# Another order of the products in each slot of a software-pipelined graph attention

## The edit

In each slot TensorE makes query/key product 1 first, then the context product; before, context came first. The projection stays last, so between the values product of a slot and product 1 of the next there is now the projection alone. ScalarE copies product 1 before it copies x, and the values before product 0. VectorE handles product 1 before the first masked maximum, makes the second and third masked maxima together, transposes the probabilities before the low part of product 0, and transposes x at the end of the slot. GpSimd makes the low part of x behind the residual's input and the edge bias. The filling of the pipeline uses the same slot functions; the written-out tail is as before. In the diff, `s.before()` is the slot before s.

```diff
--- before.py
+++ after.py
@@ -348,12 +348,12 @@
                 nc.gpsimd.tensor_tensor(p, p, r, ALU.mult).then_inc(probs_done, 1)
 
             def slot(s):
-                if s.has(4):
-                    xt_low(s)
                 if s.has(0):
                     x_and_bias(s)
                 if s.has(1):
                     edges(s)
+                if s.has(4):
+                    xt_low(s)
                 if s.before().has(-2):
                     pt_low(s.before())
                 if s.before().has(-4):
@@ -451,10 +451,10 @@
                                      bias=shift[:, h:h + 1]).then_inc(normed_done, 1)
 
             def slot(s):
+                if s.qk():
+                    qk_high(s, 1)
                 if s.has(4):
                     xt_high(s)
-                if s.qk():
-                    qk_high(s, 1)
                 if s.before().has(-3):
                     ctx_high(s.before())
                 if s.before().has(-2):
@@ -463,9 +463,10 @@
                     exps(s, 0)
                 if s.qk():
                     qk_high(s, 2)
-                    qk_high(s, 0)
                 if s.has(1):
                     v_high(s)
+                if s.qk():
+                    qk_high(s, 0)
                 if s.has(0):
                     exps(s, 1)
                     exps(s, 2)
@@ -621,30 +622,29 @@
                 if s.before().has(-4):
                     residual(s.before())
                     statistics(s.before())
+                if s.qk():
+                    qk_low(s, 1)
+                if s.before().has(-4):
+                    mean_and_var(s.before())
                 if s.has(0):
                     masked_max(s, 0)
-                if s.qk():
-                    qk_low(s, 1)
                 if s.before().has(-3):
                     ctx_low(s.before())
                 if s.has(0):
                     masked_max(s, 1)
-                if s.before().has(-4):
-                    mean_and_var(s.before())
-                if s.has(5):
-                    x_turned(s)
+                    masked_max(s, 2)
                 if s.qk():
                     qk_low(s, 2)
-                if s.has(0):
-                    masked_max(s, 2)
                 if s.has(1):
                     v_low(s)
+                if s.has(-1):
+                    probs_turned(s)
                 if s.qk():
                     qk_low(s, 0)
                 if s.has(0):
                     inverse_sums(s)
-                if s.has(-1):
-                    probs_turned(s)
+                if s.has(5):
+                    x_turned(s)
 
             for s in SLOTS:
                 if s.n == -3:
@@ -798,10 +798,10 @@
                                          for c in range(CH)]).then_inc(proj_done, 1)
 
             def slot(s):
+                if s.qk():
+                    qk_products(s, 1)
                 if s.before().has(-3):
                     context(s.before())
-                if s.qk():
-                    qk_products(s, 1)
                 if s.has(0):
                     scores(s)
                 if s.qk():
```

## The computation

```python
q = _heads(x @ Wq + bq)
k = _heads(x @ Wk + bk)
v = _heads(x @ Wv + bv)
scores = jnp.einsum('bhqd,bhkd->bhqk', q, k) / np.sqrt(64)
probs = jax.nn.softmax(scores + jnp.where(adj, 0.0, -9e15)[:, None], axis=-1)
ctx = jnp.einsum('bhqk,bhkd->bhqd', probs, v)      # heads joined to 384 columns
y = ctx @ Wf + bf
out = _layernorm(x + y, axis=-1)                   # x: (128, 128, 384)
```

## Baseline

| | before |
|---|---|
| time, median of three | 1108.38 us |
| the profiled execution's own time | 1108.2 us |
| its span in the profile | 1106.4 us |
| TensorE (PE) busy | 1072.1 us, 97% |
| VectorE (DVE) busy | 990.6 us, 90% |
| ScalarE (ACT) busy | 987.0 us, 89% |
| GpSimd (POOL) busy | 849.9 us, 77% |
| chain that ended last | PE 95% |

### Profiler output for the unedited kernel

How to read it: one execution, slowest core, us unless ns; L and a number is a source line. 1 busy time by engine, 2 the same in 40 slices (tenths; PEclk the granted TensorE clock), 3 DMA queues, 4 the chain that set the end, 5 groups by cost and what they waited for, 6 DMA issues and landing times.

```text
span 1106.4 us, 26079 instructions
## 1 busy us (share of the span) xinstructions
PE 1072.1 (97%) x8082; PEld 1068.0 (97%) x8082; DVE 990.6 (90%) x3287; ACT 987.0 (89%) x2885; POOL 849.9 (77%) x1027
## 2 busy tenths in 40 slices
PE   3899999999999999999999999999999999999996
PEld 3799999999999999999999999999999999999996
DVE  5789999999999999999999999999999999999987
ACT  3689999999999999999999999999999999999985
POOL 2478778778778778778778778778778778788775
PEclk9999999999999999999999999999999999999999
DMA  9155556655546555556555556555556555556442
GB/s 194 54 153 162 172 160 173 181 169 166 170 158 185 167 171 164 164 166 176 174 174 163 168 163 182 167 174 163 167 164 180 168 174 163 167 164 175 145 144 101
DMA packets 216827, 180.99 MB, mean 164 GB/s; under 512 B 101616, under 2 KB 200560, under 8 KB 216688
## 3 DMA queue, kind: packets, MB, share of 16 engines
q1 hardware_dynamic: 215344, 179.12, 55.5%
q10 hardware_dynamic: 1344, 0.20, 0.2%
HBM read 104.53 MB, written 74.71 MB: 162 GB/s over the span
## 4 chain that ended last, share of the span: by engine, by line
PE 95%; POOL 1%; issue 1%; ACT 1%; SPq 1%; DVE 1%; DMA 0%; POOLq 0%; ACTq 0%
PE b_ps L721 10%; PE b_ps L722 10%; PE b_ps L723 10%; PE ac_ps L721 8%; PE ac_ps L723 8%; PE ac_ps L722 8%; PE o_ps L723 6%; PE o_ps L722 6%; PE o_ps L721 6%; PE pc_ps L721 4%; PE pc_ps L722 4%; PE pc_ps L723 4%; PE sc_ps L721 4%; PE sc_ps L723 4%; PE sc_ps L722 4%
## 5 line engine op out<-in xcount | busy, mean ns | idle before, releaser
L348 POOL TENSOR_TENSOR probs<-probs,prob_inv 128x768 f32<-128x768 f32 x128 | 188.5, 1472 | 163.6 <-DVE prob_inv L618 163.6
L409 ACT ACTIVATE probs<-neg_scores,neg_max 128x128 f32<-128x128 f32 x768 | 299.6, 392 | 4.5 <-DVE neg_max L562 2.8
L325 POOL TENSOR_TENSOR pt_lo<-pt,pt_hi 128x768 fp32r<-128x768 f32 x126 | 233.0, 1849 | 12.8 <-ACT pt_hi L402 3.0
L562 DVE CUSTOM_DVE_ANT_0 neg_scores<-sc_ps,edge_bias 128x128 f32<-128x128 f32 x768 | 191.2, 286 | 27.5 <-PE sc_ps L723 21.3
L309 POOL TENSOR_TENSOR xt_lo<-xt,xt_hi 128x384 fp32r<-128x384 f32 x128 | 132.7, 1037 | 24.8 <-ACT xt_hi L396 24.8
L409 ACT ACTIVATION_READ_ACCUMULATOR probs<-neg_scores,neg_max 128x1 f32 x768 | 144.5, 188 | 0.0
L606 DVE TENSOR_TENSOR ctx_lo<-pc_ps,ctx_hi 64x384 fp32r<-64x384 f32 x250 | 138.3, 553 | 4.6 <-ACT ctx_hi L438 1.0
L595 DVE SCALAR_TENSOR_TENSOR k_lo<-ac_ps,bk_col,k_hi 64x256 fp32r<-64x256 f32 x256 | 123.3, 482 | 20.4 <-ACT k_hi L427 18.4
L320 POOL TENSOR_TENSOR x_bf<-x_in,out_bias 128x384 f32<-128x384 f32 x128 | 132.2, 1032 | 1.9 <-DVE resid L542 1.3
L427 ACT ACTIVATE k_hi<-ac_ps,bk_col 64x256 fp32r<-64x256 f32 x256 | 120.5, 471 | 12.7 <-PE ac_ps L723 3.7
L721 PE MATMUL b_ps<-wv_hi,xt_hi 128*128 128x384 f32 x384 | 128.8, 335 | 0.0
(11 more groups left out here) (104 smaller groups left out, 3927.5 us busy)
## 6 DMA issues: line engine op xcount, KB each, us to landing
moved<-turned SPq DMA_DIRECT2D x126, 384.0 KB, 2.6
pt<-moved SPq DMA_DIRECT2D x504, 96.0 KB, 2.2
x_quad<-in_x_dram SPq DMA_DIRECT2D x128, 192.0 KB, 3.8
x_in<-in_x_dram SPq DMA_DIRECT2D x128, 192.0 KB, 2.5
out_dram<-normed SPq DMA_DIRECT2D x128, 192.0 KB, 2.3
adj_in<-in_adj_dram SPq DMA_DIRECT2D x128, 16.0 KB, 2.2
stage_q<-in_L_gnn_Wq_dram SPq DMA_DIRECT2D x4, 144.0 KB, 3.3
stage_k<-in_L_gnn_Wk_dram SPq DMA_DIRECT2D x4, 144.0 KB, 4.9
```

The costliest lines, as they stand in the source:

```text
L325: nc.gpsimd.tensor_tensor(pt_lo[:, r, :].rearrange("k (h a j) -> k h a j", h=HEADS, a=QUADS), pt[:, at, :].rearrange("k (a h j) -> k h a j ...
L348: nc.gpsimd.tensor_tensor(p, p, r, ALU.mult).then_inc(probs_done, 1)
L409: last = nc.scalar.activation(probs[:, s.half(0), cols], neg_scores[:, cols], ACT.Exp, scale=-1.0, bias=neg_max[:, s.half(0), h:h + 1], ac ...
L562: last = nc.vector.tensor_tensor_reduce(out=neg_scores[:, cols], in0=sc_ps[:, cols], in1=edge_bias[:, s.half(0), :], scale=-1.0, scalar=FL ...
```

## Timing with the edit

Run time stayed within half a per cent, up by 0.26%.

| | before | after |
|---|---|---|
| time, median of 17 runs each | 1107.99 us (1107.0 to 1109.61) | 1110.69 us (1109.44 to 1113.05) |
| the profiled execution's own time | 1108.2 us | 1109.88 us |
| its span in the profile | 1106.4 us | 1108.1 us |
| TensorE busy | 1072.1 us | 1074.7 us |
| TensorE weight loads (PEld) busy | 1068.0 us | 1061.4 us |

The ratio is 1.0026 with a 95% interval of 1.0019 to 1.0032: 2.7 us slower. The mean slot is the distance of the first values matmuls of successive slots, taken from the timeline's starts.

The account below looks back on a forecast made before the run. The prediction took TensorE, busy for 97% of the span, to bound the kernel. Steady slots summed to 0, the start to at most half a microsecond either way, giving 1109 us, range 1099 to 1119.

Parts of the forecast that it names:

- likeliest case: Whole kernel: time within 0.2% of the kernel before, chance 0.48; faster had 0.24, slower 0.28.
- the change removes no steady wait: TensorE, steady slots: no matrix product is taken away and no steady wait exists to remove; the change can only make one.
- the chain from v_hi to product 1: Slot boundary: from v_hi copy's start to the next product into b_ps takes 1.21 us, leaving 0.2 us to spare.
- ScalarE and VectorE should be free: Slot boundary: the new orders of v_hi and v_lo should keep both engines free; both have some 10% idle time.
- the slow matmul pitch: First 18 matmuls of a slot: 0.118 us each stays behind the projection; all at 0.113 would give 10 us, 1099 us.
- The strongest way to the other side: Slot boundary: late v_hi or v_lo uses up 0.2 us; TensorE waits some 0.1 us in 124 slots, about 1121 us.
- At most half a microsecond either way at the start: Start of the kernel, outside the steady slots: a gain or loss of at most half a microsecond.
- both signs: Steady slots: faster matmuls could gain up to 10 us; a late v_hi or v_lo could lose time, to about 1121 us.
- Its sum for the steady slots: Steady slots: context gains 1.06 us for its own waits, scores keep their place, so the change in time is 0.

## Afterwards

### Why the prediction was right in its range and wrong in its likeliest case

The main cause of the measured outcome, 1110.69 us against 1107.99, is a late release of query/key product 1 at every second slot boundary. The values and product 1 of the next slot use the same place in PSUM (b_ps), so product 1 has to wait until ScalarE and VectorE have made the copies v_hi and v_lo of the values. Between the two only the projection is left, 1.56 us. In even slots (those whose product 2 is a q) VectorE still makes the low part of query/key product 2 when it could begin v_lo, so v_lo starts 0.17 us later than in odd slots. TensorE then loses 0.02 us before product 1 and 0.08 us behind its first matmul. Moving v_lo ahead of that one operation, and nothing else, removed all these stalls and took the kernel from 1110.69 to 1103.32 us. With TensorE's order alone put back it took 1107.62 us, so the loss comes only with TensorE's new order; the new orders of the other engines alone cost nothing, and without them TensorE's new order costs 20.6 us. In the changed kernel the stalls cost about 6 us and a faster context product returns 3.

Point by point:

- That the change removes no steady wait, because there is none, and can only make one. Right. In the kernel before, v_lo made 0.26 us earlier in even slots left the time at 1107.99 us.
- That the chain from v_hi to product 1 leaves 0.2 us to spare. This is the step that failed. It took the 1.21 us from the start of v_hi to product 1 at an early slot where TensorE had been standing still, and ended the chain at the first matmul. In a running stream the thing to be in time for is the weight load of that matmul, which starts 0.17 us before it, with the last projection matmul (at an undisturbed boundary of the changed kernel, the load at 526.58 and the matmul at 526.75). From the end of v_lo to that load is 0.12 us. The chain without any delay, v_hi 0.37 us after the last values matmul starts, v_lo 0.51 us later and 0.56 us long, then 0.12 us, gives a load 1.56 us after that matmul starts. The last projection matmul starts 0.17 + 1.56 - 0.17 = 1.56 us after it. So nothing is to spare, in place of 0.2 us. The kernel with v_lo moved shows just this: the load starts at 532.95, v_lo's end plus 0.12, and so does the last projection matmul. A delay of 0.16 us in the end of v_lo is then felt in full by the load. The first matmul takes up most of it, because it follows its load by 0.03 us in place of 0.17, and only 0.02 us shows in front of it; the second matmul is 0.08 us late on top.
- That ScalarE and VectorE should be free, with some 10% idle time. Half right. ScalarE started v_hi on time in both kinds of slot (0.37 to 0.39 us). VectorE did not in even slots, although it was idle for 11% of the span: a pair of slots has three k and three q, a k takes VectorE 0.97 us and a q 0.48, and two of the k fall between the v_lo of an odd slot and the v_lo of the even slot after it. In the other interval it stands idle for 0.75 us waiting for k_hi, against one wait of 0.35 us (for the softmax sums) in the fuller one. A share of idle time over the span says nothing of the interval that is too full.
- That the slow matmul pitch stays with the place behind the projection. Only in part. Product 1 keeps 0.118 us in that place, context in second place turns to 0.113 after three matmuls. That gave 0.025 us a slot, about 3 us, of the 10 us that the prediction priced for all 18 matmuls of the two products. It came with TensorE's order: with the old order and all other orders new, context took 1.060 us, and with the new order and all others old 1.037.
- The strongest way to the other side: v_lo late, a wait of 0.1 us in each of 124 slots, about 1121 us. The mechanism was right. That one stall costs 0.10 us was met by luck: the prediction named 0.1 us as the wait and derived it from nothing, and the wait is 0.02 us, the rest the loss behind the first matmul. It was mis-sized in its number, every second boundary, and in what is given back: 1110.69 us.
- At most half a microsecond either way at the start. In the profiled executions the start gave 0.56 us back, which is within what the start differs between executions, and the end 0.85, which the prediction had at nothing.

So the forecast had the right place and both signs, held the time in 1099 to 1119 us, and put its best chance (0.48) on no change because a margin of nothing was read as 0.2 us. Its sum for the steady slots, 0, was not met: they took 3.1 us more. That the time stayed so near to 1109 us is in part luck, since 6 us of stalls met 3 us of faster matmuls and 1.4 us at the ends.

The Trainium skill, page "TensorE: Matmul & The Clock Gate", section "Architectural detail: the array is 16× 32×32, not 1× 128×128", says that TensorE's queue can pull a weight load ahead of matmuls in flight. The trace agrees: the load at 526.58 starts while the last projection matmul (526.57 to 526.91) is in flight, and its own matmul starts at 526.75. The trace also shows that where the product still waits for a semaphore its load isn't pulled ahead (load at 518.36, matmul at 518.39), and that the second matmul then follows the first by 0.193 us instead of 0.117. This went together at all 59 held boundaries; that the missing lead and not the short stop costs the 0.076 us is suggested by a stop ten times as long that cost the same, and was not tested by itself.

What stays open: why matmuls of the same size run at 0.118 us behind the projection and at 0.113 later, and what makes the switch. It isn't the operands of product 1 (product 0 has the same shape and moving operand at 0.113), nor the orders of the other engines (the switch came with the scores product in the kernel before and in the one with TensorE's order put back alone). No run separated what is left. The granted clock is 1.000 in both profiled executions. Open too is why the kernel with v_lo moved beats its forecast by 1.3 us in the median (1103.32 against 1104.6): its one trace, of an execution of 1104.82 us, doesn't show it.

### What to carry to other kernels

When a product reuses a place in PSUM, measure the slack of the release up to the first weight load of that product, not up to its first matmul, and do so for each kind of slot in the cycle, not for the mean. Where two products swap places, write down for each one what now stands between it and its last reader: here 2.6 us of matmuls became 1.56, while from the last values matmul to the end of v_lo it still takes 1.44 us, and one operation of 0.48 us in the wrong place on VectorE decided between 2.7 us slower and 4.6 us faster. A wait too short to open a gap between matmul rows shows in the rows of the weight loads.

### What the runs showed of the hardware

- Where product 1's weight load had to wait, a stall of 0.02 us before the product cost 0.10 us: the first matmul starts 0.03 us behind its own weight load, and the second matmul 0.19 us behind the first instead of 0.12. With a stall of 0.25 us the second was as late (0.20 us).
- From the end of a VectorE operation to the start of the weight load that waited for it, 0.12 us passed, in all three kernels where it was read (518.24 to 518.36, 532.83 to 532.95, 517.14 to 517.26).
- In these traces matmuls of 256 columns at the full granted clock (1.000) go at one of two pitches, 0.118 or 0.113 us, and keep to it for 12 matmuls or more; over 18 matmuls in 124 slots the difference would be about 10 us in 1108.
